# Spreading the relative value products evenly and moving small pieces of work between engines

## The diff under test

The relative value products of a group are cut into eight parts of four queries, where they were seven parts of 4 to 6; they start one step earlier and end in the same step. VectorE masks the outputs of unit k - 3 at the end of step k, where it masked those of unit k - 4 at the beginning. VectorE sums and divides the relative results one step earlier for the first half of a group. In stage one the residue copies go from ScalarE to GpSimd, and the subtractions for the last two of four hidden tiles go from GpSimd to VectorE. A clearing of `qbd` on GpSimd stands ahead of two small operations instead of behind them.

```diff
@@ -39,7 +39,7 @@
 RC = 2 * HD + 1
 QH = QN // 2
 LO = COLS // 2
-REL_PARTS = (4, 4, 4, 4, 5, 5, 6)
+REL_PARTS = (4,) * 8
 EW = 2 * S - J
 ESTART = EW - S
 EWIN = S + J * (Q0 - 1)
@@ -260,7 +260,7 @@
         nat_hi_ready, nat_lo_ready = sem("nat_hi_ready"), sem("nat_lo_ready")
         qhi_ready, khi_ready, qlo_ready, klo_ready = sem("qhi_ready"), sem("khi_ready"), sem("qlo_ready"), sem("klo_ready")
         v_copied, h_ready, hid_used, f_ready, y_ready = sem("v_copied"), sem("h_ready"), sem("hid_used"), sem("f_ready"), sem("y_ready")
-        hhi_ready, hlo_ready, xhi_ready, xlo_ready = sem("hhi_ready"), sem("hlo_ready"), sem("xhi_ready"), sem("xlo_ready")
+        hhi_ready, hlo_ready, xhi_ready, xlo_ready = sem("hhi_ready"), (sem("hlo_ready0"), sem("hlo_ready1")), sem("xhi_ready"), sem("xlo_ready")
         bias_ready = sem("bias_ready")
         nat_out = v["nat_out"]
         q_out, kst_in, y_out = v["q_out"], v["kst_in"], v["y_out"]
@@ -373,21 +373,13 @@
 
                 act.wait_ge(h_ready, c * FT + f + 1)
 
-                wait(act, hlo_ready, c * FT + f - 1)
+                wait(act, hlo_ready[1 - f // 2], FT // 2 * (c + f // 2 - 1) + f % 2 + 1)
                 nc.scalar.activation(hf[:, f % 2, :], ps_s[:, 0, f % 2, :], ACT.Relu, bias=bcol[:, 2 + f:3 + f])
 
                 wait(act, hid_used, (c - 1) * FT + f + 1)
                 nc.scalar.activation(hid[:, 0, f, :], ps_s[:, 0, f % 2, :], ACT.Relu,
                                      bias=bcol[:, 2 + f:3 + f]).then_inc(hhi_ready, 1)
 
-            def residues(part, s, i, p):
-
-                own = part.rearrange("p (n j x q y) -> p n j x q y", n=NQB, j=J, x=B // 2, y=2)[:, :, :, 2 * i + p, :, :]
-                for b in range(2):
-                    ins = nc.scalar.activation(own[:, :, :, :, b], q_nat[:, i % 2, s, :, 2 * p + b, :].rearrange("p n (q j) -> p n j q", j=J),
-                                               ACT.Copy)
-                return ins
-
             copy_xT(0, 0)
             act.wait_ge(w_in, 144)
 
@@ -399,16 +391,14 @@
 
                     if p == 0 and i >= 2:
                         act.wait_ge(nat_out[i % 2], 32)
+                        act.wait_ge(qhi_ready, 2 * i - 2)
+                        act.wait_ge(qlo_ready, 2 * i - 2)
                     nc.scalar.activation(q_nat[:, i % 2, 0, :, 2 * p:2 * p + 2, :], natural(ps_o[:, :]),
                                          ACT.Identity, bias=bcol[:, 0:1]).then_inc(nat_hi_ready, 1)
-                    act.wait_ge(nat_hi_ready, c + 1)
-                    residues(q_hi, 0, i, p).then_inc(qhi_ready, 1)
                     if not (last and p == 1):
                         copy_xT(c + 1, 1 - p)
                     hidden(c, 0)
                     hidden(c, 1)
-                    act.wait_ge(nat_lo_ready, c + 1)
-                    residues(q_lo, 1, i, p).then_inc(qlo_ready, 1)
                     act.wait_ge(k_ready, c + 1)
                     nc.scalar.activation(k_hi[:, tiles(i, p, CH * P)], ps_r[:, :], ACT.Identity,
                                          bias=bcol[:, 1:2]).then_inc(khi_ready, 1)
@@ -430,21 +420,32 @@
                 pool.wait_ge(var_ready, c + 1)
                 nc.gpsimd.tensor_tensor(rstd[:, p, :], vare[:, p, :], neghalf[:, :], ALU.pow).then_inc(rstd_ready, 1)
 
+            def residues(part, s, i, p):
+
+                pool.wait_ge((nat_hi_ready, nat_lo_ready)[s], 2 * i + p + 1)
+                own = part.rearrange("p (n j x q y) -> p n j x q y", n=NQB, j=J, x=B // 2, y=2)[:, :, :, 2 * i + p, :, :]
+                for b in range(2):
+                    ins = nc.gpsimd.tensor_copy(own[:, :, :, :, b],
+                                                q_nat[:, i % 2, s, :, 2 * p + b, :].rearrange("p n (q j) -> p n j q", j=J))
+                return ins
+
             def hidden_low(c, f):
 
                 pool.wait_ge(hhi_ready, c * FT + f + 1)
-                nc.gpsimd.tensor_tensor(hid[:, 1, f, :], hf[:, f % 2, :], hid[:, 0, f, :], ALU.subtract).then_inc(hlo_ready, 1)
-
+                nc.gpsimd.tensor_tensor(hid[:, 1, f, :], hf[:, f % 2, :], hid[:, 0, f, :], ALU.subtract).then_inc(hlo_ready[0], 1)
+
+            nc.gpsimd.memset(v["qbd"][:, :, :, :, :].rearrange("p s g h c -> p (s g h c)").bitcast(F32), 0.0).then_inc(zero_q, 1)
             inverse_deviation(0, 0)
             inverse_deviation(1, 1)
-            nc.gpsimd.memset(v["qbd"][:, :, :, :, :].rearrange("p s g h c -> p (s g h c)").bitcast(F32), 0.0).then_inc(zero_q, 1)
 
             def body(i, last):
                 for p in range(2):
                     if not last:
                         inverse_deviation(2 * i + p + 2, p)
-                    for f in range(FT):
-                        hidden_low(2 * i + p, f)
+                    residues(q_hi, 0, i, p).then_inc(qhi_ready, 1)
+                    hidden_low(2 * i + p, 0)
+                    residues(q_lo, 1, i, p).then_inc(qlo_ready, 1)
+                    hidden_low(2 * i + p, 1)
                     if isinstance(i, int) and i + p == 0:
                         nc.gpsimd.memset(v["qrel"][:, :, :, :].rearrange("p h j c -> p (h j c)").bitcast(F32), 0.0).then_inc(zero_q, 1)
             loop(pool, body)
@@ -550,6 +551,10 @@
                         in1=k_hi[:, tiles(i, p, CH * P)], op0=ALU.add, op1=ALU.subtract).then_inc(klo_ready, 1)
                     if not last:
                         normalize(i + 1, p, c + 2)
+                    for f in range(FT // 2, FT):
+                        dve.wait_ge(hhi_ready, c * FT + f + 1)
+                        nc.vector.tensor_tensor(hid[:, 1, f, :], hf[:, f % 2, :], hid[:, 0, f, :],
+                                                ALU.subtract).then_inc(hlo_ready[1], 1)
                     dve.wait_ge(v_ready, c + 1)
                     v4 = ps_y[:, :].rearrange("p (t g e) -> p t g e", t=CH, g=G)
                     v_hi = v_sb[:, tiles(i, p), :, 0:VD]
@@ -628,7 +633,7 @@
 
                 wait(pe, y_ready, c)
                 for f in range(FT):
-                    pe.wait_ge(hlo_ready, c * FT + f + 1)
+                    pe.wait_ge(hlo_ready[f // 2], FT // 2 * c + f % 2 + 1)
                     for t in range(CH):
                         for x in range(2):
                             ins = nc.tensor.matmul(ps_f[:, P * t:P * t + P], hid[:, x, f, P * t:P * t + P],
@@ -869,6 +874,8 @@
                 if first % QH == 0:
 
                     wait(pe, rsum_ready, 2 * (BG * qb + bg) + first // QH)
+                if first == 0:
+                    pe.wait_ge(lo_ready, KH * (UNITS * qb + 8 * bg + 8))
                 if bg == 0:
                     pe.wait_ge(gwin_ready, QN // 8 * qb + (last - 1) // 8 + 1)
                 for q in range(first, last):
@@ -886,7 +893,7 @@
 
                 for bg in range(BG):
                     for back in range(2):
-                        part = k + UNITS * back - (10 + 8 * bg)
+                        part = k + UNITS * back - (9 + 8 * bg)
                         if 0 <= part < len(REL_PARTS) and not (back and isinstance(qb, int) and qb == 0):
                             relative(qb - back, bg, part)
 
@@ -1166,7 +1173,7 @@
 
                 for bg in range(BG):
                     for half in range(2):
-                        at = 14 + 8 * bg + 3 * half
+                        at = 13 + 8 * bg + 4 * half
                         if k == at % UNITS and (at < UNITS or unit(qb, -1)):
                             return qb - at // UNITS, bg, half
 
@@ -1178,8 +1185,6 @@
 
                     wait(dve, shifted, n - 1)
                     nc.vector.tensor_reduce(mcol[:, k % 2, :], ps_tb, X_AXIS, ALU.max).then_inc(mcol_ready, 1)
-                    if unit(qb, k - 4):
-                        mask_outputs(*unit(qb, k - 4))
                     if unit(qb, k - 5):
                         low_outputs(*unit(qb, k - 5))
                     rel = relative_of(qb, k)
@@ -1200,6 +1205,8 @@
                     rel = relative_of(qb, k - 1) if k else None
                     if rel:
                         divide_relative(*rel)
+                    if unit(qb, k - 3):
+                        mask_outputs(*unit(qb, k - 3))
             dve.wait_ge(qrel_in, 16 * NDMA)
             for x in range(4):
                 if x % 2 == 0:
@@ -1238,7 +1245,6 @@
                     nc.vector.tensor_tensor(y_v[:, qh, b0:b0 + 4, :], (ps_t, ps_o)[half][:, :].rearrange("p (b n) -> p b n", b=4),
                                             y_v[:, qh, b0:b0 + 4, :], ALU.add).then_inc(y_sum_ready, 1)
 
-            mask_outputs(NQB - 1, UNITS - 4)
             low_outputs(NQB - 1, UNITS - 5)
             low_outputs(NQB - 1, UNITS - 4)
             outputs(UNITS - 3)
```

## What the kernel has to compute

```python
xn = layernorm(x)                                  # x: (16, 256, 128) float32
q, k, v = (proj(xn, W, b) for ...)                 # (b, 16 heads, 256, 8)
idx = clip(r[None, :] - r[:, None], -128, 128) + 128
content = einsum('bhqd,bhkd->bhqk', q, k)
relative = einsum('bhqd,qkd->bhqk', q, rel_k[idx])
w = softmax((content + relative) / sqrt(8))
out = einsum('bhqk,bhkd->bhqd', w, v) + einsum('bhqk,qkd->bhqd', w, rel_v[idx])
attention = out.transpose(0, 2, 1, 3).reshape(B, S, D) @ Wo.T + bo
ffn = relu(xn @ quantize(W1).T + b1) @ quantize(W2).T + b2
return x + attention + ffn
```

## Baseline

| | us |
|---|---|
| median of 3 runs | 612.52 |
| profiled execution | 610.89 |
| its span | 609.1 |
| PE busy (matmul) | 533.7 (88%) |
| DVE busy (VectorE) | 508.8 (84%) |
| ACT busy (ScalarE) | 466.0 (77%) |
| POOL busy (GpSimd) | 149.5 (25%) |
| mean granted TensorE clock | 0.962 |

### Its profile

One profiled execution on the slowest core, in us unless ns is written; L12 is line 12 of the kernel. 1 busy time (PEld: TensorE's weight loads), 2 busy tenths in 40 slices (PEclk: granted clock), 3 DMA queues, 4 the chain that ended last, 5 costly groups with the idle time before them and its releaser, 6 DMA issues.

```text
span 609.1 us, 25643 instructions
## 1 busy us (share of the span) xinstructions
PE 533.7 (88%) x10578; PEld 489.7 (80%) x10578; DVE 508.8 (84%) x1353; ACT 466.0 (77%) x993; POOL 149.5 (25%) x170
## 2 busy tenths in 40 slices
PE   0777796689999999999999999999999999999996
PEld 0354464578989898898989898999898989898896
DVE  6798967699888989888888888888888888989734
ACT  1686885589887978898889788878887898879511
POOL 4345554032222213131313131313122222210000
PEclk9997999799999999999999999989999999999778
DMA  8312565911000010101010101010100001000243
GB/s 184 125 45 77 129 111 133 161 27 29 12 20 15 17 23 8 27 7 28 4 29 4 30 3 30 2 30 5 26 11 22 13 19 18 15 3 4 64 116 104
DMA packets 75835, 26.34 MB, mean 43 GB/s; under 512 B 55008, under 2 KB 72904, under 8 KB 75592
## 3 DMA queue, kind: packets, MB, share of 16 engines
q1 hardware_dynamic: 74832, 24.19, 17.9%
q10 hardware_dynamic: 888, 0.53, 0.3%
HBM read 13.16 MB, written 8.40 MB: 35 GB/s over the span
## 4 chain that ended last, share of the span: by engine, by line
PE 51%; DVE 15%; issue 14%; ACT 1%; DVEq 0%; ACTq 0%
PE ps_r L878 11%; PE ps_r L880 10%; PE ps_s L950 8%; PE ps_o L848 6%; DVE obd L1143 5%; PE ps_t L938 5%; PE ps_o L852 4%; PE ps_o L850 4%; DVE mcol L1180 3%; DVE big L1113 2%; DVE mx L1109 2%; PE ps_s L902 1%; PE ps_y L862 1%; PE ps_t L927 1%; PE ps_o L927 1%
## 5 line engine op out<-in xcount | busy, mean ns | idle before, releaser
L756 POOL COPY by_q_room<-qrel 96x256 uint32<-96x256 uint32 x120 | 98.3, 821 | 340.8 <-PE ps_t L938 293.9
L1113 DVE TENSOR_TENSOR big<-p,big 128x512 f16<-128x512 f32 x256 | 172.1, 673 | 0.1
L1027 ACT ACTIVATE big<-p 128x512 f16<-128x512 f32 x256 | 161.5, 632 | 6.1 <-PE ps_r L880 6.1
L878 PE MATMUL ps_r<-gwin,big 128*128 128x17 f16 x1024 | 133.3, 207 | 0.0
L880 PE MATMUL ps_r<-gwin,big 128*128 128x9 f16 x1024 | 132.6, 203 | 0.0
L1180 DVE TENSOR_REDUCE mcol<-ps_t 128x4 bf16<-128x512 bf16 x128 | 88.2, 689 | 53.0 <-PE ps_t L938 53.0
L880 PEld LDWEIGHTS ps_r<-gwin,big 128*128 128x128 f16 x1024 | 128.2, 164 | 0.0
L878 PEld LDWEIGHTS ps_r<-gwin,big 128*128 128x128 f16 x1024 | 125.9, 162 | 0.0
L1007 ACT ACTIVATE p<-ps_s 128x512 f32<-128x512 f32 x128 | 77.8, 607 | 46.0 <-PE ps_s L950 44.0
L848 PE MATMUL ps_o<-v_sb,big 128*128 128x33 f16 x1024 | 90.6, 178 | 21.5 <-DVE obd L1143 7.8
L848 PEld LDWEIGHTS ps_o<-v_sb,big 128*128 128x128 f16 x1024 | 80.9, 96 | 33.0 <-issue 31.7
(11 more groups left out here) (110 smaller groups left out, 873.7 us busy)
## 6 DMA issues: line engine op xcount, KB each, us to landing
kst<-big SPq DMA_DIRECT2D x48, 64.0 KB, 2.0
qrel<-qr_dram SPq DMA_DIRECT2D x192, 16.0 KB
qbd<-q_dram SPq DMA_DIRECT2D x192, 16.0 KB
q_dram<-by_q_room SPq DMA_DIRECT2D x8, 256.0 KB, 3.1
y_dram<-big SPq DMA_DIRECT2D x4, 512.0 KB, 4.4
qr_dram<-big SPq DMA_DIRECT2D x4, 512.0 KB, 8.3
big<-y_dram SPq DMA_DIRECT2D x4, 512.0 KB, 6.9
out<-big SPq DMA_DIRECT2D x4, 512.0 KB, 3.2
```

Source lines behind the costliest of these rows:

```text
L878: nc.tensor.matmul(r_ps[:, q % QH, :], hi, win, start=(q % QH == 0 and kh == 0), stop=False, skip_group_check=True)
L1027: nc.scalar.activation(probs[:, k // 8, 0, kh, k % 8, :], p32[:, k % 2, kh, :], ACT.Copy).then_inc((hi0_ready, hi_ready)[kh], 1)
L1113: nc.vector.tensor_tensor(probs[:, k // 8, 1, kh, k % 8, :], p32[:, k % 2, kh, :], probs[:, k // 8, 0, kh, k % 8, :], ALU.subtract).then_i ...
```

## Expected

TensorE was taken to set the pace in attention, ScalarE to be busiest in stage one; 612.5 - 13 (masking) - 5 (even parts) + 1.5 (new wait) + 3 (stage one) = 599 us, range 590 to 609.

## Measured

The changed kernel took 577.93 us (median of 4 runs, 577.22 to 579.58), the kernel before 612.12 us beside it. The profiled execution has a span of 575.3 us (before 609.1), with nearly the same mean TensorE clock (0.967, before 0.962).

What follows compares the result with a forecast made beforehand.

Steps and rivals of the forecast that it cites:

- Where the gain would come from: Attention stage: TensorE's idle time, 20.1 us ahead of the value products and 6.4 us ahead of the transposes of the maxima.
- the first term: Attention stage: masking moved to the end of the step before gives back some 13 of 20.1 us ahead of value products.
- The second term: Attention stage: four queries of relative products in every step win back 5 of 6.4 us ahead of the transposes.
- The new wait: Attention stage: the new first part wants the value window ScalarE copies in the same step, costing 1 to 2 us.
- Stage one: Stage one: VectorE becomes the limit, a loss of about 0.4 us a chunk, 3 us in all.
- the prediction's slow case: Stage one loses 0.7 us per chunk, GpSimd's copies run slower than ScalarE's, VectorE limits attention: 617 us; chance of slower 0.09.
- The way to the other side: Attention stage: VectorE becomes the chain and keeps the gain, while stage one loses: 617 us; chance of slower 0.09.

## Review

### Why the direction was right and the size wrong

**The main cause.** In every step TensorE held its value products until VectorE had masked the older outputs out of the same PSUM bank, and VectorE did that only behind the column maximum. Moving the masking alone to the end of the step before took the kernel from 612.1 to 586.7 us, 25.4 of the 34 us, and the gap of 0.26 us a step was gone; delaying it by 0.2 us within its old step, with no work added, made the kernel 638.2 us.

**Where the gain would come from** was read rightly: the idle time ahead of the value products, and that ahead of the transposes of the maxima. Cutting the relative products into even parts, and nothing else, brought 9.7 us (602.5 us). The two by themselves add up to 35.1 us, and together, with the old stage one, they brought 33.2 us (579.0 us).

**The step that failed is the size of the first term.** The first term is what the earlier masking gives back. The prediction read 20.1 us of idle time ahead of the value products from the matmul rows and expected 13 of it back. It was 25.4, and this alone is 12 of the 21 us by which the forecast missed. The matmul row is the wrong one for this: a matmul's record runs on for some 180 ns after its start, so at the beginning of each gap the row still shows the last one as busy. The weight loads, about 100 ns each, show 30.9 us ahead of the same products, of which 0.9 was left after the change. The kernel with the masking moved alone tells the two rows apart. Its steps are 0.18 us shorter on average. The idle time ahead of value products and transposes together fell by 0.17 us a step on the weight-load rows and by 0.11 on the matmul rows. Taking only two thirds of a gap that belonged wholly to the wait that was removed was the second half of the error. The Trainium skill, "Perfetto Trace Analysis", section "Identifying the Most-Contended Engine", says that matmul busy share is a poor measure of how close a kernel is to the roofline, and points to the busy share of the weight loads, among others; this trace agrees: between 150 and 300 us the idle share of the loads fell from 9.3 to 2.3%, 7.0 points, that of the matmuls from 6.3 to 1.0%, 5.3 points, and the step got 7.0% shorter.

**The second term was too small as well**: 5 us expected of even parts, 9.7 measured. The idle time ahead of the transposes, from which it was taken, is 6.4 us on the matmul rows and 7.9 us on the loads between 150 and 580 us. Over the whole span the loads have 12.7 us of it, and with even parts 4.4, which is 8.3 us less. It stood in the steps without relative products, 0.55 us in each. Such a step took 3.40 us, paced by VectorE and hardly shorter than one of four queries, while steps with five and six queries took 3.8 and 4.0 us; with even parts the mean step went from 3.58 to 3.51 us.

**The new wait** for the window of relative values that ScalarE copies in the same step was priced at 1 to 2 us. Ahead of the relative products of the changed kernel TensorE sat idle 1.2 us on the matmul rows, 0.8 of it for that copy, and 1.8 us on the weight-load rows: within the price.

**Stage one** was priced at 3 us lost, and this term missed too. With stage one put back the kernel took 579.0 us, against 577.9 for the full change, so the move costs nothing that shows. VectorE did become the busiest engine of the stage (27.11 of 30 us between 60 and 90 us, before 24.63), but the stage did not grow by it. VectorE took on 11.6 us of subtractions, but it got room: its wait for the high part of the keys, which ScalarE writes, fell from 8.2 to 3.6 us, and its normalizations fell from 957 to 782 ns each, 4.7 us of busy time in all. That ScalarE came to the keys earlier because it had no residues to copy fits its order of work, but was not tried alone. Nor were the residue copies slower on GpSimd, as the prediction's slow case had them: 477 ns each, against 490 on ScalarE.

**The sum as measured**: 612.1, less 25.4 for the masking and 9.7 for the even parts, plus 1.9 that the two do not give together, less 1.0 with the new stage one, is 577.9 us.

**The way to the other side**, VectorE as the new limit, came half true. VectorE is 99% busy between 150 and 300 us now, but it kept no gain back: the step is 3.33 us, where it was 3.58. Before, it had sat idle ahead of most column maxima, 46.7 us between 150 and 530 us, and the masking moved into that idle time. Whether it is the limit alone is not shown, since TensorE's matmuls are 99% busy too.

### What to carry to other kernels

When two engines hand work back and forth in every step, look at what stands in the consumer's path only because of its place in the producer's order: a short operation (0.28 us here) behind a longer one can delay the consumer in every iteration. Its place in the list counts as much as its length: changing places with one neighbour, 0.2 us later, cost 26 us here. Size a gap on TensorE from the weight-load rows and compare the end of the last load with the ends of all operations that the next one waits for, also where the profile names no releaser. Then ask which engine is next: as long as none of its work is taken away, its idle time per step bounds the gain. Between 150 and 300 us VectorE was busy 88% of the time, 3.15 of the 3.58 us of a step, so it had 0.43 us free. The gain was 0.25 us a step, and VectorE is now busy 3.29 of 3.33 us.

### What the runs showed of the hardware

In the two pairs shown here, of a VectorE subtraction and a GpSimd copy, the one that started first took its usual time, and the other was stretched. Before, a subtraction of VectorE (two inputs in SBUF) that started 0.12 us ahead of a GpSimd copy took 0.68 us and the copy 1.06 us. The kernel before, in order of time, VectorE and then GpSimd:

```profile
321.39 0.68 DVE L1113 TENSOR_TENSOR big<-p,big 128x512 f16<-128x512 f32 x1
```

```profile
321.51 1.06 POOL L756 COPY by_q_room<-qrel 96x256 uint32<-96x256 uint32 x1 [0.37 <-ACT s L1000]
```

After, in a pair where the copy started first by 0.06 us, the copy took 0.63 us and the subtraction 1.12 us:

```profile
336.80 1.12 DVE L1120 TENSOR_TENSOR big<-p,big 128x512 f16<-128x512 f32 x1
```

```profile
336.74 0.63 POOL L761 COPY by_q_room<-qrel 96x256 uint32<-96x256 uint32 x1 [0.37 <-ACT s L1007]
```

In the attention stage of the kernel before, such a subtraction and a copy overlap 60 times, and VectorE starts first in 58 of them; each of these 58 subtractions took 0.65 to 0.69 us. In the changed kernel they overlap 82 times, and GpSimd starts first in 52, where the subtractions took 0.98 us on average. Over the whole page the copies went from 821 to 724 ns and the subtractions from 673 to 732 ns, first before, then after:

```profile
L756 POOL COPY by_q_room<-qrel 96x256 uint32<-96x256 uint32 x120 | 98.3, 821 | 340.8 <-PE ps_t L938 293.9
L1113 DVE TENSOR_TENSOR big<-p,big 128x512 f16<-128x512 f32 x256 | 172.1, 673 | 0.1
```

```profile
L1120 DVE TENSOR_TENSOR big<-p,big 128x512 f16<-128x512 f32 x256 | 187.3, 732 | 0.0
L761 POOL COPY by_q_room<-qrel 96x256 uint32<-96x256 uint32 x120 | 86.8, 724 | 324.8 <-PE ps_t L945 278.8
```

That is 59 ns in each of 256, 15 us more on an engine that is now 99% busy, and 97 ns less in each of 120 on one that mostly waits. How much of it is in the 577.9 us was not tried. The Trainium skill, "SBUF — State Buffer", section "Who interferes with whom", says that a VectorE instruction with two SBUF inputs and a GpSimd instruction that reads SBUF exclude each other, and that the order of issue decides which of them blocks. These rows agree for the most part: from the end of the copy at 337.37 the stretched subtraction had 0.55 us left, most of the 0.67 us that one takes on average with no copy beside it.
